# Attention's first rows: rope tables on GpSimd, moments one stage earlier, low halves moved

### Which function is being tuned?

```
x = x + expert_by_token(layernorm(x), itok, ctx)        # stage 1
x = x + routed_ffn(layernorm(x), ...)                   # stage 2: 16 experts, top 4, and a shared one
x = x + attention(layernorm(x), ctx, wq, wk, wv, wo, wk_ctx, wv_ctx, q_norm_w, k_norm_w)   # stage 3
x = x + top2_ffn(layernorm(x), ...)                     # stage 4: 8 experts, top 2

# attention: 16 query heads of 128, 4 key/value heads, 256 own rows, 256 context rows
q, k, v      = x @ wq, x @ wk, x @ wv
k_ctx, v_ctx = ctx @ wk_ctx, ctx @ wv_ctx
q, k, k_ctx  = rms_norm(q) * q_norm_w, rms_norm(k) * k_norm_w, rms_norm(k_ctx) * k_norm_w
q, k         = q * cos + rotate_half(q) * sin, k * cos + rotate_half(k) * sin
out          = softmax(q @ [k_ctx, k].T / sqrt(128) + causal) @ [v_ctx, v] @ wo
```

### What does the change do?

The moments of rows 512 to 1023 and their power of -1/2 move to the end of the routed feed-forward. The rope tables are made by GpSimd from a scaled head norm. The projection of the last of the four first row tiles uses another pair of banks, and TensorE waits for the second half of `hT` later. On the vector engine the low halves of `hT` and V stand later among the work of the first row tiles.

```diff
--- before.py
+++ after.py
@@ -595,6 +595,7 @@
                 split_lo(i * 2 + 2, 0)
             attention_weights.split_lo(p)
             next_norm.gpsimd(p, 0)
+            next_norm.gpsimd(p, 1)
 
         @block.scalar
         def _(act):
@@ -769,6 +770,8 @@
             next_norm.vector_moments(v, 0)
             add(LAST, 1, 0)
             next_norm.vector_normalize(v, 0)
+            v.wait_ge(added, (LAST + 1) * HT + 1)
+            next_norm.vector_moments(v, 1)
             next_norm.vector_lo(v, 0)
 
 
@@ -891,7 +894,7 @@
         block = ctx.enter_context(nc.Block())
 
 
-        first_banks = {(0, 1): banks[2:4], (1, 0): banks[0:2], (1, 1): banks[6:8]}
+        first_banks = {(0, 1): banks[2:4], (1, 0): banks[0:2], (1, 1): banks[2:4]}
 
         def keys_of(j):
 
@@ -929,9 +932,18 @@
 
         @block.gpsimd
         def _(p):
-            norm.gpsimd(p, 1)
             p.memset(power[:], -0.5).then_inc(s["power_set"], 1)
-            p.wait_ge(s["power_set"], 1)
+            p.wait_ge(weights.tables_loaded, 64)
+            p.tensor_scalar(headnorm[:, 0, :], headnorm[:, 0, :], -SCALE, None,
+                            ALU.mult).then_inc(s["power_set"], 1)
+            p.wait_ge(s["power_set"], 2)
+            H2 = HD // 2
+            for m in range(2):
+
+                wide = headnorm[:, m:m + 1, :].to_broadcast([P, 2, HD])
+                p.tensor_tensor(cosw[m][:], cos[:], wide, ALU.mult).then_inc(s["constants"], 1)
+                p.tensor_tensor(sinw[m][:, :, 0:H2], sin[:, :, 0:H2], wide[:, :, H2:], ALU.mult).then_inc(s["constants"], 1)
+                p.tensor_tensor(sinw[m][:, :, H2:], sin[:, :, H2:], wide[:, :, 0:H2], ALU.mult).then_inc(s["constants"], 1)
 
             def squares(g, j):
 
@@ -953,7 +965,7 @@
             for g, j in ((0, 0), (0, 1), (1, 0)):
                 squares(g, j)
                 inverse_root(g, g, j)
-            p.wait_ge(s["constants"], 4)
+            p.wait_ge(s["constants"], 6)
             squares(1, 1)
             rope(p, 1, 1)
             inverse_root(1, 1, 1)
@@ -1168,7 +1180,7 @@
             project(0, 0, 1, two=first_banks[0, 1])
             project(1, 1, 0, two=first_banks[1, 0])
             turn_qk(0, 0, 1)
-            norm.wait_half(pe, 1)
+            pe.wait_ge(s["copied"], 2)
             project(1, 1, 1, (0, 1), first_banks[1, 1])
             pe.wait_ge(s["qkT_hi"], 2)
             pe.wait_ge(s["qkT_lo"], 2)
@@ -1177,6 +1189,7 @@
             pe.wait_ge(s["copied"], 3)
             scores(0, 0, 0)
             scores(0, 0, 1)
+            norm.wait_half(pe, 1)
 
             def step(g, b, n, kv):
                 before = kv if b else kv - 1
@@ -1309,33 +1322,21 @@
                     v.scalar_tensor_tensor(x[:, t, :], banks[7][:, j * D:j * D + D], rtotal[:, g % 2, n:n + 1],
                                            x[:, t, :], ALU.mult, ALU.add).then_inc(s["out_added"], 1)
 
-            norm.vector_moments(v, 1)
             norm.vector_normalize(v, 1)
-            v.wait_ge(weights.tables_loaded, 64)
-            H2 = HD // 2
-            for m, scale in ((0, -SCALE), (1, 1.0)):
-
-                wide = headnorm[:, m:m + 1, :].to_broadcast([P, 2, HD])
-                own.tick(v.scalar_tensor_tensor(cosw[m][:], cos[:], scale, wide, ALU.mult, ALU.mult))
-                own.tick(v.scalar_tensor_tensor(sinw[m][:, :, 0:H2], sin[:, :, 0:H2], scale, wide[:, :, H2:],
-                                                ALU.mult, ALU.mult))
-                own.settle(v)
-                v.scalar_tensor_tensor(sinw[m][:, :, H2:], sin[:, :, H2:], scale, wide[:, :, 0:H2],
-                                       ALU.mult, ALU.mult).then_inc(s["constants"], 2)
-            v.wait_ge(s["constants"], 4)
+            v.wait_ge(s["constants"], 6)
             rope(v, 0, 0)
             sum_squares(0, 0)
-            norm.vector_lo(v, 1)
-            v_lo(0, 0, 0)
-            v_lo(0, 0, 1)
             add_rope(0, 0, 0)
             rope(v, 0, 1)
             sum_squares(0, 1)
+            v_lo(0, 0, 0)
             qkT_lo(0, 0, 0)
             add_rope(0, 0, 1)
+            norm.vector_lo(v, 1)
             rope(v, 1, 0)
             sum_squares(1, 0)
             qkT_lo(0, 0, 1)
+            v_lo(0, 0, 1)
             add_rope(1, 1, 0)
             row_max(0, 0, 0)
             row_max(0, 0, 1)
```

### What does the profiler show before the change?

The page is one execution under the profiler, slowest core; times in us unless marked ns, Lnnn a source line. Parts: engine busy times, 40 slices in busy tenths (PEclk is TensorE's granted clock), DMA queues, the critical chain, the costliest instruction groups (busy, mean ns, idle before and its releaser), DMA issues. The chain is left out here.

```text
span 865.0 us, 15585 instructions
## 1 busy us (share of the span) xinstructions
PE 793.8 (92%) x5055; PEld 707.0 (82%) x5055; DVE 719.6 (83%) x1584; ACT 456.9 (53%) x949; POOL 351.7 (41%) x404
## 2 busy tenths in 40 slices
PE   4898999999777999999999999998967899999995
PEld 3675888888666888998899879988845899999995
DVE  5776698888888999999999999999967688888882
ACT  2112422222125766667666666666513578777772
POOL 2201122212335655666555565564101354444433
PEclk9998999999978999999999999999975799999998
DMA  6001011111010010000100100000034778798822
GB/s 241 1 0 37 20 37 55 41 49 36 1 49 1 26 49 2 1 7 24 46 2 1 43 2 1 1 1 1 2 117 166 239 213 226 204 252 217 225 46 25
DMA packets 24247, 58.55 MB, mean 68 GB/s; under 512 B 5161, under 2 KB 11569, under 8 KB 23665
## 3 DMA queue, kind: packets, MB, share of 16 engines
q1 hardware_dynamic: 18128, 48.75, 16.9%
q0 software_dynamic: 5760, 7.87, 5.7%
q10 hardware_dynamic: 288, 1.05, 0.4%
HBM read 51.63 MB, written 6.03 MB: 67 GB/s over the span
## 5 line engine op out<-in xcount | busy, mean ns | idle before, releaser
L1030 ACT ACTIVATE PT_hi<-bank 128x384 fp32r<-128x384 f32 (+1 forms) x128 | 69.9, 546 | 96.2 <-PE bank L1133 96.2
L1285 DVE CUSTOM_DVE_ANT_0 minus_scores<-bank,above,r 128x384 f32<-128x384 f32 (+1 forms) x128 | 86.7, 678 | 7.0 <-POOL r L950 5.7
L1022 ACT ACTIVATE probs<-minus_scores,minus_highest 128x384 f32<-128x384 f32 (+1 forms) x128 | 85.5, 668 | 8.8 <-DVE minus_highest L1285 8.8
L1570 POOL DMA_INDIRECT out_x<-d_y_rows,d_scatter_index x30 | 50.8, 1693 | 91.5 <-DVE d_y_rows L1787 86.9
L1294 DVE TENSOR_TENSOR PT_lo<-bank,PT_hi 128x384 fp32r<-128x384 f32 (+1 forms) x128 | 79.0, 618 | 6.0 <-ACT PT_hi L1030 5.9
L1768 DVE TENSOR_TENSOR d_w_lo<-d_w_raw,d_w_hi 128x1024 fp32r<-128x1024 f32 x60 | 73.4, 1226 | 7.6 <-ACT d_w_hi L1599 6.9
L941 POOL TENSOR_TENSOR squares<-q_rows 128x512 f32<-128x512 f32 x32 | 33.8, 1057 | 99.6 <-ACT kv_rows L992 98.1
L88 PE MATMUL bank<-d_hT_of_slot_hi,d_w_lo 128*128 128x256 f32 x240 | 69.8, 291 | 2.4 <-DVE d_hT_of_slot_lo L1778 2.4
L1133 PE MATMUL bank<-ident,probs 128*128 128x128 f32 x448 | 69.8, 272 | 2.0 <-DVE PT_lo L1294 2.0
L89 PE MATMUL bank<-d_hT_of_slot_lo,d_w_hi 128*128 128x256 f32 x240 | 68.7, 286 | 0.0
L90 PE MATMUL bank<-d_hT_of_slot_hi,d_w_hi 128*128 128x256 f32 x240 | 68.5, 286 | 0.0
(11 more groups left out here) (265 smaller groups left out, 2737.3 us busy)
## 6 DMA issues: line engine op xcount, KB each, us to landing
d_w_raw<-in_wd SPq DMA_DIRECT2D x60, 512.0 KB, 4.7
b_w_raw<-in_wb SPq DMA_DIRECT2D x17, 384.0 KB, 3.0
c_w_raw<-in_wqkv SPq DMA_DIRECT2D x4, 1024.0 KB, 4.8
c_wo_raw<-in_wo SPq DMA_DIRECT2D x4, 512.0 KB, 3.5
ctxT_raw<-in_ctxT ACTq DMA_DIRECT2D x2, 512.0 KB, 7.0
x<-in_x SPq DMA_DIRECT2D x2, 512.0 KB, 7.1
h_rows<-h SPq DMA_DIRECT2D x2, 512.0 KB, 5.4
out_x<-x SPq DMA_DIRECT2D x1, 1024.0 KB, 8.4
```

Of the source, the lines that this page charges most:

```text
L1022: act.activation(probs[:, slot, 0:keys], minus_scores[:, slot, 0:keys], ACT.Exp, bias=minus_highest[:, slot:slot + 1], scale=-1.0, accum_o ...
L1030: act.activation(PT[0][:, n // 4, 0:kt, n // 2 % 2, j * P:j * P + P], banks[2 + j][:, 0:kt * P].rearrange("p (k n) -> p k n", k=kt), ACT.C ...
L1285: v.tensor_tensor_reduce(minus_scores[:, slot, 0:keys], banks[slot][:, 0:keys], weights.above[:, KEYS - keys:], r[:, b % 4, n % 2, n // 2: ...
L1570: p.indirect_dma_start(out=out, in_=y[:, i % 2, t, :], in_offset=None, compute_op=ALU.add, out_offset=bass.IndirectOffsetOnAxis(ap=scatter ...
```

### How long did it take before?

| what | value |
|---|---|
| time, median of 3 runs | 866.73 us (863.71 to 868.48) |
| the profiled execution: its own time, its span | 866.76 us, 865.0 us |
| busy over the span: TensorE, vector engine, ScalarE, GpSimd | 92%, 83%, 53%, 41% |
| 236 to 244 us: TensorE, vector engine busy; granted clock | 6.17, 4.80 of 8.00 us; 0.50 |
| 244 to 252 us | 7.90, 7.38 of 8.00 us; 0.90 |
| 252 to 260 us | 3.33, 7.35 of 8.00 us; 0.74 |
| 260 to 268 us | 5.30, 7.43 of 8.00 us; 0.62 |
| 268 to 276 us | 6.85, 6.23 of 8.00 us; 1.00 |
| 292 to 340 us | 46.52, 45.66 of 48.00 us; 1.00 |

### What was predicted before the run?

The vector engine's chain was taken to decide up to attention's first row maxima, with TensorE and ScalarE waiting. Terms 0.3 + 0.75 + 1.28 + 0.7 - 1.0 = 2.0 us late; forecast 868.6 us, range 866.0 to 871.0.

### Did it help?

Change in run time: +0.30%.

| what | before | after |
|---|---|---|
| time, median of 20 runs each | 867.47 us (863.71 to 868.50) | 869.76 us (867.74 to 871.73) |
| ratio to before, 95% interval | | 1.0030 (1.0022 to 1.0037) |
| the profiled execution: its own time, its span | 866.76, 865.0 us | 870.24, 868.4 us |
| busy: TensorE, vector engine, ScalarE, GpSimd | 793.8, 719.6, 456.9, 351.7 us | 794.8, 717.9, 457.5, 355.3 us |

The kernel is slower by 2.3 us, 0.3%: the interval lies clear of 1, and the half per cent that was forecast holds it. GpSimd's busy time grew by 3.6 us, the vector engine's fell by 1.7 us, and the others grew by 1.0 us at most: what counts is where the work stands and what waits for it.

A forecast was written before the change was run, and what follows sets the result against it.

The forecast's parts named there:

- the half per cent that was forecast: Whole kernel: time stays within 0.5% of before, chance 0.84; 0.03 faster and 0.13 slower by over 0.5%.
- The part in front: Before the first rope product: second-half moments and table products leave the vector engine, gaining nothing; stage end delayed 0.3 us.
- Without the low halves the first rope sum gains 1.2 us: First rope sum on the vector engine: starts after GpSimd's reciprocal root at 251.88, not at 253.10 us.
- ScalarE's copy of the third row tile waits for V's low half: First row tiles: copy at about 257.1, not 255.08 us; second rope sum near 260.0, not 259.23, 0.75 us late.
- hT's low half (1.28 us): Vector engine's chain after the second rope sum: hT's low half follows there and adds 1.28 us.
- V's second low half, 0.7 us: Vector engine's chain after the second rope sum: one low half of V adds about 0.7 us.
- Less contention and shorter later waits: Second rope sum (1.58 us beside GpSimd) and later waits: may give back 1 us.
- The delay is carried to the end: After the first row tiles: the 2.0 us delay lasts to the end, TensorE being busy throughout.
- The other side: First heads: later scores keep TensorE's clock low, loss doubles or more, to 872 us; chance 0.13 of over 0.5% slower.
- the V term: Vector engine's chain after the second rope sum: the about 0.7 us for one low half of V.
- the turn-round: ScalarE's third-row-tile copy waits for V's first low half, delaying q and k's low halves; second rope sum 0.75 us late.
- No measurable change: Whole kernel: the sum of 2.0 us late is 0.2%, taken as not measurable.

### Why was the prediction right?

The main cause of the 2.3 us is the new place of the low halves on the vector engine, which sets the pace from the first sums of squares to the first row maximum. That chain took 18.05 us before and 20.33 us after. It is shown from both sides: with the low halves put back and all else changed, the kernel took 867.03 us beside 867.05 us (ratio 0.9996, 0.9981 to 1.0010); with only the low halves moved it took 869.15 us (ratio 1.0030, 1.0018 to 1.0042), like the whole change (1.0030). Within it, the low half of hT is the larger part: put back alone it shortened the chain by 1.20 us, V's first low half put back alone by 0.53 us. This split rests on one trace each; the intervals of the times (1.2 us under to 1.3 us over, and 0.2 to 2.5 us over the kernel before) overlap.

Step by step:

- *The part in front is not on the path; it may delay the start by 0.3 us.* Right on both counts. It gains nothing: the vector engine's idle time ahead of the first rope product went from 0.37 to 4.66 us. And it delays the start: the first projection began 6.63 or 6.64 us behind the last additions of the stage in front in all four kernels with the new front part, and 6.30 or 6.31 us in the two without it. No time here is sharp enough to show these 0.33 us. The forecast had them from the moments on the vector engine; in the trace GpSimd's power behind those moments is the last work of the stage. No run separates the two.
- *Without the low halves the first rope sum gains 1.2 us, not their 2.7 us, because they hid GpSimd's reciprocal root.* Right: 1.09 us, with a bare wait of 1.54 us for the root.
- *ScalarE's copy of the third row tile waits for V's low half, and the second rope sum comes 0.75 us late.* Right in mechanism: the copy started at 258.25 us after 255.08 us, released by V's low half, and a 2.00 us wait for the high halves of q and k followed. Counted from the first sums, the second rope sum came 1.38 us late. Of that 0.72 us is the longer first rope sum, which the forecast did not have and which stands with the contention below; 0.66 us is left for this step.
- *hT's low half (1.28 us) follows on the chain.* Right: 1.20 us in the trace, and 1.20 us when it alone was put back.
- *V's second low half, 0.7 us.* Too large: 0.42 us. The 0.7 us had been read from a stretch in which GpSimd's squares ran beside it, from 251.85 us on.
- *Less contention and shorter later waits give back 1 us.* This is the term that was mis-sized: together they came to nothing. The second rope sum did fall from 2.44 to 1.32 us. But the first rose from 1.72 to 2.44 us and the third from 1.32 to 2.14 us, with more of GpSimd's squares beside them now: -1.12 + 0.72 + 0.82 = +0.42 us. The rest of the chain, mostly shorter waits, gave back 0.42 us.
- *The delay is carried to the end because TensorE is busy.* Right as far as the next norm: the two traces are 2.74 us apart at the first row maximum and 2.34 us at the next norm, and TensorE was busy for 98.1 us of the 100 us from 340 to 440 us in both. Behind it single executions differ by more than the change is worth: from the next norm to the end of the span passed between 240.7 and 243.3 us in the six traces.
- *The other side, the clock staying at the lower level into the heads.* It did not happen: the granted clock was 1.00, the upper level, from 268 to 276 us in both traces.

So the mechanism was right, and the sum was closer than its terms. The forecast added up to 2.0 us, counted from 866.73 us (three executions; over 20 the kernel before took 867.47 us); the same terms in the traces are 0.33 + 0.66 + 1.20 + 0.42 + 0.00 = 2.6 us, and the times say 2.3 us. The missing give-back of 1.0 us was in part balanced by the V term, which was 0.28 us too large, and by 0.17 us in the turn-round and hT's low half. That is luck. "No measurable change" was too strong: 20 executions of each do resolve the 0.3%. That contention is the reason for the longer rope sums is read from the traces alone; no kernel was run to isolate it.

### What carries over to other kernels?

Before work is moved out of a stretch, look whether it fills a wait there for another engine: work in the shadow of a wait is free only in that place, and behind it costs its whole length (here 1.20 us for the low half of hT). For every small instruction that is moved later, ask who waits for it, since a copy on another engine may be released by it and bring back a second wait. Taking work off an engine ahead of a point where it waits for another engine only lengthens the wait.

### What did the runs show of the hardware?

- In these traces the vector engine and GpSimd held each other up on rows in SBUF. The last, small instruction of the third rope sum (128x128) took 0.29 us before, and 1.10 us when it started at 269.10 us, 0.02 us behind GpSimd's squares; it ended at 270.20 us, just behind those (269.08 + 1.04 = 270.12 us). GpSimd's squares of the key rows took 1.19 us beside a rope sum at 253.34 us and 0.62 us at 260.41 us. The Trainium skill, "SBUF — State Buffer", section "Who interferes with whom", says that the two share a pair of ports as an exclusive lock, and that when a vector-engine instruction runs in a mode that uses two ports, which a `tensor_scalar` like this one can enter, the second to issue blocks until the first is done. By that rule the small instruction waits for nearly all of the squares; the trace agrees.
- When TensorE's clock rose from its lower level (1.2 GHz) to its upper (2.4 GHz) during the first projection differed between executions. The changed kernel and the one with all low halves back have the same instructions up to there, and TensorE was idle for 2.16 and 2.15 us ahead of that projection. From 244 to 245 us the granted clock was 0.50 in the first and 1.00 in the second, and from the projection's first matmul to the first rope product passed 246.74 - 240.06 = 6.68 us and 245.80 - 239.75 = 6.05 us. So the start of attention jitters by 0.63 us, more than the 0.33 us that the part in front costs.
